# One burst of value products per batch, and eight buffers of turned probabilities

**Profile.** One profiled execution on the slowest core, in us unless ns is written; L12 is line 12 of the kernel. 1 busy time (PEld: TensorE's weight loads), 2 busy tenths in 40 slices (PEclk: granted clock), 3 DMA queues, 4 the chain that ended last, 5 costly groups with the idle time before them and its releaser, 6 DMA issues. The chain is left out here.

```text
span 394.7 us, 11535 instructions
## 1 busy us (share of the span) xinstructions
PE 341.8 (87%) x3556; PEld 263.2 (67%) x3556; DVE 271.2 (69%) x1247; ACT 224.1 (57%) x527; POOL 217.6 (55%) x405
## 2 busy tenths in 40 slices
PE   2885899999999997986789899998796999999992
PEld 1764778777887776774678777777563756566662
DVE  5643999999999997965446667666953149644453
ACT  1546487899989985685566667664461341222220
POOL 8777345788888984885743333320114244655551
PEclk9989599999999999998799999999999899999997
DMA  6989898789899887246344655671006420443410
GB/s 120 233 226 202 164 219 199 163 208 201 201 181 197 190 189 171 54 91 150 84 98 111 149 131 141 129 149 28 2 22 195 139 75 7 96 151 102 139 28 27
DMA packets 76927, 52.89 MB, mean 134 GB/s; under 512 B 34448, under 2 KB 68064, under 8 KB 76880
## 3 DMA queue, kind: packets, MB, share of 16 engines
q1 hardware_dynamic: 75840, 51.73, 56.0%
q0 software_dynamic: 512, 0.48, 0.9%
q10 hardware_dynamic: 528, 0.10, 0.2%
HBM read 32.24 MB, written 20.05 MB: 132 GB/s over the span
## 5 line engine op out<-in xcount | busy, mean ns | idle before, releaser
L1475 DVE CUSTOM_DVE_ANT_0 bank<-bank,decayed_e 128x128 f32<-128x128 f32 x256 | 67.2, 325 | 1.1 <-issue 0.5
L1486 DVE TENSOR_REDUCE top<-bank 128x4 bf16<-128x512 f32 x64 | 44.2, 690 | 29.5 <-PE bank L738 29.1
L646 POOL TENSOR_TENSOR stk<-stk 128x512 f32<-128x512 f32 x32 | 40.7, 1276 | 40.8 <-ACT stk L1349 39.3
L1153 ACT ACTIVATE prob_t<-bank 128x512 f32<-128x512 f32 x64 | 38.1, 597 | 34.0 <-PE bank L767 33.5
L1721 DVE TENSOR_TENSOR stk<-bank,stk 128x512 f32<-128x512 f32 x32 | 22.1, 692 | 46.1 <-POOL stk L646 45.0
L1349 ACT ACTIVATE stk<-bank 128x512 f32<-128x512 f32 x32 | 19.0, 597 | 54.5 <-PE bank L1049 53.0
L481 POOL TENSOR_TENSOR rest<-pf,parts 128x512 f32<-128x512 f32 (+1 forms) x32 | 29.2, 914 | 37.3 <-ACT parts L1132 37.1
L1143 ACT ACTIVATE prob<-bank 128x512 f32<-128x512 f32 x64 | 39.3, 613 | 17.4 <-PE bank L717 16.8
L789 PE MATMUL bank<-prob_t,vmix 128*32 128x128 f32 x1024 | 43.0, 281 | 5.9 <-ACT pvs L1178 5.9
L487 POOL TENSOR_TENSOR parts<-rest,parts 128x512 bf16<-128x512 f32 (+1 forms) x32 | 29.2, 914 | 30.1 <-ACT parts L1136 30.0
L1062 PEld LDWEIGHTS bank<-w,stk 128*128 128x128 f32 x256 | 33.4, 193 | 17.1 <-issue 8.6
(11 more groups left out here) (201 smaller groups left out, 804.8 us busy)
## 6 DMA issues: line engine op xcount, KB each, us to landing
stk<-parts_dram SPq DMA_DIRECT2D x32, 384.0 KB, 5.5
stk<-shares_dram SPq DMA_DIRECT2D x64, 128.0 KB, 3.0
parts_dram<-parts SPq DMA_DIRECT2D x32, 192.0 KB, 2.4
parts_dram<-parts SPq DMA_DIRECT2D x48, 128.0 KB, 2.4
stk<-parts_dram SPq DMA_DIRECT2D x32, 192.0 KB, 3.7
parts_dram<-parts SPq DMA_DIRECT2D x32, 96.0 KB, 2.0
parts_dram<-parts SPq DMA_DIRECT2D x48, 64.0 KB, 1.8
w<-in_L_ffn_w_dram SPq DMA_DIRECT2D x3, 512.0 KB, 9.2
```

What stands on the lines that cost most here:

```text
L646: pool.tensor_tensor(h1[kk % 2], sg[kk % 2], share[kk], ALU.mult).then_inc(weighted, 1)
L1153: act.activation(prob_t[g][:].rearrange("p h t -> p (h t)"), bank[2 + g % 2][:], ACT.Exp).then_inc(L2.exped, 1)
L1475: m = dve.tensor_tensor_reduce(out=bank[g % 2][:, 128 * j:128 * j + 128], in0=bank[g % 2][:, 128 * j:128 * j + 128], in1=decayed_e[:, g % ...
L1486: dve.tensor_reduce(top[:, b.par, GH * g:GH * g + GH], bank[0][:].rearrange("p (h t) -> p h t", h=GH), AX.X, ALU.max).then_inc(L2.maxed, 1)
```

**Timings so far.**

| | before |
|---|---|
| median of 3 runs | 395.5 us (393.35 to 396.28) |
| profiled execution, span | 394.7 us |
| TensorE (PE) busy | 341.8 us, 87% |
| VectorE (DVE) busy | 271.2 us, 69% |
| ScalarE (ACT) busy | 224.1 us, 57% |
| 52 to 140 us, self-attention: PE, DVE, ACT busy | 82.8, 83.0, 77.5 of 88 us |
| 225 to 290 us, cross-attention: PE, DVE, ACT busy | 59.2, 46.9, 39.4 of 65 us |
| 1,024 value products (line 789), PE busy | 43.0 us |

**Computes.**

```
# both attentions, 16 heads of 8 features
attn = softmax(scores + 0.5 * esc)          # self-attention; esc = (eq.ek) * scale * decay
attn = softmax(Q @ K.T / sqrt(8))           # cross-attention
ctx  = einsum('bhqk,bhkd->bhqd', attn, v)   # the value products
out  = ctx @ Wo.T + bo
x    = layernorm(x + ...)
```

**Change tried.** In both attentions the burst for the first eight heads of a batch moves from its own unit to just ahead of the burst for the last eight. The buffers of turned probabilities become eight, four for each parity of the batch, and ScalarE's waits before it fills one look one batch further back.

```
-        prob_t = [sb(f"prob_t{g}", [128, GH, S]) for g in range(NG)]
+        prob_t = [[sb(f"prob_t{p}{g}", [128, GH, S]) for g in range(NG)] for p in range(2)]
...
-                                      prob_t[2 * m + e][:, j, :], start=(e == 0), stop=(e == 1),
+                                      prob_t[b.par][2 * m + e][:, j, :], start=(e == 0), stop=(e == 1),
...
-                if g == 1 and b2.live:
-                    weigh(L1, b2, 0)
                 if g == 2 and ahead.live:
                     project1(ahead, 0)
                 if g == 3 and b2.live:
+                    weigh(L1, b2, 0)
                     weigh(L1, b2, 1)
...
-                if wg % 2 == 1 and wb.live:
-                    weigh(L2, wb, wg // 2)
+                if wg == 3 and wb.live:
+                    weigh(L2, wb, 0)
+                    weigh(L2, wb, 1)
...
-                if not isinstance(u, int) or u >= 4:
-                    act.wait_ge(L2.pv, b.n * NM + g // 2 - 1)
+                if not isinstance(u, int) or u >= 2 * NG:
+                    act.wait_ge(L2.pv, b.n * NM + g // 2 - 3)
...
-                if not isinstance(u, int) or u >= 4:
-                    act.wait_ge(L.pv, b.n * NM + g // 2 - 1)
-                act.copy(prob_t[g][:].rearrange("p h t -> p (h t)"), bank[3][:]).then_inc(L.turned_ev, 1)
+                if not isinstance(u, int) or u >= 2 * NG:
+                    act.wait_ge(L.pv, b.n * NM + g // 2 - 3)
+                act.copy(prob_t[b.par][g][:].rearrange("p h t -> p (h t)"), bank[3][:]).then_inc(L.turned_ev, 1)
```

More of the change, by code:

```diff
@@ L1148, in exponent2 @@
                 act.wait_ge(L2.shifted, u + 1)
-                if not isinstance(u, int) or u >= 4:
-                    act.wait_ge(L2.pv, b.n * NM + g // 2 - 1)
+                if not isinstance(u, int) or u >= 2 * NG:
+                    act.wait_ge(L2.pv, b.n * NM + g // 2 - 3)
                 else:
                     act.wait_ge(L1.pv, NM * NB)
-                act.activation(prob_t[g][:].rearrange("p h t -> p (h t)"), bank[2 + g % 2][:], ACT.Exp
+                act.activation(prob_t[b.par][g][:].rearrange("p h t -> p (h t)"), bank[2 + g % 2][:], ACT.Exp
                                ).then_inc(L2.exped, 1)
```

**Estimate beforehand.** The prediction took TensorE's in-order queue as nearly full in both attentions, with VectorE just as full in the first. It summed -4 us (second) and +2.5 us (first) to about -1.5 us: 394.0 us, 389.5 to 398.5 in 8 of 10 cases.

**Outcome.** New time over old: 1.0097, so slower.

The changed kernel is slower: 396.76 us against 393.98 us, medians of 20 runs each; the ratio is 1.0097 with a 95% interval of 1.0072 to 1.0123, about +3.8 us (2.8 to 4.9). The ratio compares fast runs alone; the medians of all runs differ by 2.8 us, the low end of its interval. The two profiled executions differ by only 0.4 us in span (395.1 against 394.7), because the one of before was a long one for its kernel: its span alone is above the median time of 393.98 us. Stages are therefore compared by their slots, not by the whole spans.

A forecast was written before the change was run, and what follows sets the result against it.

The forecast's parts named there:

- the cross-attention's term: Second attention: merging the bursts saves 0.28 us a batch on TensorE's queue, about -4 us over sixteen batches.
- +0.16 us a batch on a loop that runs through both engines: First attention: 0.24 us won in the second unit, 0.40 us added in the fourth; +2.5 us over sixteen batches.
- A second burst directly behind the first costing 0.40 us in place of 0.68 us: Second attention, TensorE: a value-product burst directly behind another avoids one entry and exit, 0.28 us less a batch.
- The unit that loses its burst is set by TensorE's queue: Second attention: TensorE's queue, not the maximum, sets that unit in a slot of about 6.05 us; about -4 us.
- The strongest way to the other side: Doubled burst delays the fourth unit's score, VectorE idles 0.40 us a batch (+6.4 us), second attention returns 3.2 us: 398.7 us.

**Why the prediction was wrong.**

Forecast was a small gain, -1.5 us: +2.5 us in the self-attention and -4 us in the cross-attention. Measured was +3.8 us (2.8 to 4.9). The range, 389.5 to 398.5 us, holds the 396.76 us, but the direction was wrong, and the step that failed is the cross-attention's term, "Sixteen batches: about -4 us": with the change made there alone the kernel took as long as before, ratio 1.0008 (0.9970 to 1.0045), which is -1.2 to +1.8 us. The forecast was counted from 395.5 us, the median of three runs; over twenty runs the kernel before took 393.98 us, so that the 394.0 us forecast looks nearer to the 396.76 us than the forecast gain was.

The main cause of the measured outcome is in the self-attention. There the slot, the time that the pipeline takes for one batch in four units of four heads, grew from 8.15 to 8.41 us, because the merged burst lengthens a loop between TensorE and ScalarE: TensorE's subtraction of the maxima has 1.05 us of value products ahead of it in the fourth unit of a slot, where it had 0.60 us; ScalarE's exponentials follow the subtraction, and TensorE's score in the second unit of the next slot waits 0.87 us for the last of them. With the change made in the self-attention alone the slot was 8.41 us and the kernel 4 to 10 us slower than before. With only the order of ScalarE's queue changed, so that one copy stood behind the two instructions TensorE waits for, and TensorE's program left as it was, the slot went from 8.41 back to 8.13 us, and the ratio to the kernel before from 1.0097 to 1.0049 (1.0013 to 1.0086, which overlaps the 1.0072 to 1.0123 of the changed kernel).

- **"+0.16 us a batch on a loop that runs through both engines": the mechanism was right, the size too small.** The slot grew by 0.26 us. The forecast set 0.24 us won behind the earlier burst against 0.40 us added ahead of the subtraction. The second half of the burst added 1.05 - 0.60 = 0.45 us; the score's start behind the exponential's start moved from 0.91 to 0.71 us, 0.20 us won. That makes +0.25 us; of the loop's two parts the one on TensorE grew by a further 0.15 us and the one through ScalarE shrank by a further 0.14 us, and these cancel. The term's total, +2.5 us over sixteen batches, came out near what was seen by luck: the loss in a slot was larger, and over the nine steady slots alone it was 2.5 us.
- **A second burst directly behind the first costing 0.40 us in place of 0.68 us: nearly right.** It was 0.45 us, so 0.23 us less a batch on TensorE's queue. After a burst the weight loading stood still for 0.20 us, both behind 16 and behind 32 products, so that one of two such pauses was saved. The Trainium skill, TensorEngine Tiling (Array Packing), Key Properties, says that changing the tiling mode drains TensorE; the trace agrees, with those 0.20 us.
- **"The unit that loses its burst is set by TensorE's queue", hence -4 us over sixteen batches: wrong.** With the change in the cross-attention alone no gain was measured. Slots of the changed kernel without a further wait were 5.70 us, 0.30 us shorter than before, about the 0.28 us forecast. Others were not: TensorE waited up to 0.68 us for VectorE's maximum where it had waited 0.34 us, and in the kernel with the cross-attention alone changed a score waited 0.48 us for its operands to come from DRAM, in a slot of 6.49 us. That TensorE meets these waits because it arrives earlier is a reading and not shown by a run of its own. At the end of the stage the first half of a batch's value products used to be done ahead of a wait of 1.39 us for VectorE; now all of it follows. From the first to the last batch of the cross-attention the traces show 90.1 us before and 89.3 us after, 90.1 us with the cross-attention alone changed.
- **The strongest way to the other side** was told as VectorE standing idle for the doubled burst, 0.40 us in each of sixteen batches, with 3.2 us given back by the cross-attention, 398.7 us. VectorE did stand idle, up to 0.8 us in one wait and 5.8 us in all from 65 to 135 us, where it was 1.4 us before. But with only ScalarE's copy moved the merged burst still stood ahead of the score that VectorE needs, VectorE's wait fell to 3.8 us, and the slot was as short as before: the burst's delay of VectorE alone does not set the slot. With the merged burst put behind the fourth unit's score the slot grew further, to 8.65 us, and VectorE waited for the next score instead. With the burst at the end of the unit, behind the subtraction, TensorE's wait for the exponential went away, VectorE waited 0.71 us a slot for a score, and most slots were 8.49 us. And nothing measurable was given back by the cross-attention.

What stays open: the nine steady slots account for 2.5 us of the 3.8 us. With ScalarE's copy moved the slot is as short as before and the kernel is still slower by 0.5 to 3.4 us. No run tells where that remainder lies. One trace for each kernel is too few to find it: between the attentions, from 140 to 205 us, the granted clock was 0.92 on average in the trace before and 0.95 in the one after, which alone can hide a difference of this size.

**What to carry to other kernels.**

Fewer entries into a special mode of an engine save queue time, here 0.23 us a batch, but the saved work is worth only what the stage's loop gives for it. Where two engines are full and hand results to one another through in-order queues, write the loop down, as the instructions from one handover to the next until it closes, and add its pieces up to the slot; here 0.45 us more work in that loop, less 0.20 us won in it, lengthened every steady slot by 0.26 us, and the burst moved out of it met other waits in slots of about the same length. Two short bursts that fill waits can be better than one long one that comes behind the wait.

**What was not expected.**

- Each of two ScalarE results, an exponential and a copy one instruction behind it, held TensorE at the same place in the loop. With one of them made earlier the wait of 0.87 us became waits of 0.64 and 0.23 us and the slot stayed at 8.41 us; with both made earlier it fell to 8.13 us. The Trainium skill, PSUM — Partial Sum Buffer, Engine vs sequencer instructions, says that ScalarE's queue is strictly first in, first out, and that matmuls start in program order; the traces agree, in that a copy which held ScalarE's queue for 0.25 us (from 116.41 to the next start at 116.66 us), moved behind two others, shortened the slot by 0.28 us.
- TensorE's busy time fell by 7 us (341.8 to 334.8 us) in a kernel that became 3.8 us slower.
